# Buffers given back by thirds, a shorter lead at the end, and the k/v closing work moved into the first turn of a graph-transformer layer

## What was changed

The rows-gathered semaphores and the sum's counter are split in three. POOL waits for one third of the old sum before it gathers that third; PE waits for one third of the gather before it sums it; DVE rebuilds a third of the one-hots when that third has been summed. From turn 23 the lead is one tile, so that the edges of tile 48 are summed at the "late" places of turn 23, not at the "soon" ones. The chain that closes the k/v stage becomes pieces of turn 0 (`kv 0` to `kv 2`), with buffers and banks of its own or of the still idle experts, and the splitting of the last two experts' weights becomes two more pieces of turn 0 on ACT and DVE. The order of the other pieces stays.

```diff
-        kvm = two(3584, KH * P).rearrange("p (k c) -> p k c", k=KH)
-        kvmT = two(3840, KH * P).rearrange("p (k c) -> p k c", k=KH)
+        kvm = sb("kvm", [P, KH, P])
+        kvmT = sb("kvmT", [P, KH, P])
...
-        PE_ORDER = ["x_trans", "l1 0", "l1 1", "q", "agg soon 0", "combT", "agg soon 1", "l1 2", "l2 0", "h_trans",
-                    "l1 3", "bias2", "norm", "gin1", "l2 1", "norm2", "agg soon 2", "l2 2", "l1 4", "out 0", "out 1",
+        PE_ORDER = ["x_trans", "l1 0", "l1 1", "q", "kv 0", "agg soon 0", "combT", "agg soon 1", "l1 2", "l2 0",
+                    "h_trans", "kv 1", "l1 3", "bias2", "kv 2", "norm", "gin1", "l2 1", "norm2", "agg soon 2",
...
-                    "l2 3", "l1 5", "agg late 0", "l2 4", "l1 6", "tok_trans", "l1 7", "l2 5", "router", "l2 6",
-                    "l2 7", "agg late 1", "agg late 2"]
+                    "l2 2", "l1 4", "out 0", "out 1", "l2 3", "l1 5", "agg late 0", "l2 4", "l1 6", "tok_trans",
+                    "l1 7", "l2 5", "router", "l2 6", "l2 7", "agg late 1", "agg late 2"]
...
-        PHASES = ((8, 4), (16, 3), (STEPS + 1, 2))
+        PHASES = ((8, 4), (16, 3), (23, 2), (STEPS + 1, 1))
...
+                    if key in ("kv", "late_weights"):
+                        if isinstance(n, int) and n == 0:
+                            once_fn(key, int(arg[0]))
+                        continue
...
+        LATE_W = (9, 10)
+        for hooks in BESIDE.values():
+            hooks[:] = [h for h in hooks if not (h.split()[0] in ("hi", "lo", "load") and int(h.split()[1]) in LATE_W)]
...
                 pool.wait_ge(s_idx[u], r * 16 + 16)
...
-                if not (isinstance(r, int) and r == 0):
-
-                    pool.wait_ge(c_agg.sem, tile - 1)
-                    if not isinstance(r, int):
-                        pool.sem_inc(s_grant, 1)
-                for j in range(J):
-                    gather(u, j, s_gath[u])
+                for part in range(CUTS):
+                    if not (isinstance(r, int) and r == 0):
+
+                        pool.wait_ge(c_cut.sem, (tile - 2) * CUTS + (part + 1))
+                        if not isinstance(r, int):
+                            pool.sem_inc(s_grant, 1)
+                    for j in range(part * JC, (part + 1) * JC):
+                        gather(u, j, s_gath[u][part])
...
-                        pe.wait_ge(s_gath[i], s * (16 * J) + 16 * J)
+                    pe.wait_ge(s_gath[i][part], s * (16 * JC) + 16 * JC)
                     c_hot.wait(pe, s, i * CUTS + part + 1)
                     for j in range(part * JC, (part + 1) * JC):
                         last = chunk_sum(i, j)
-                    if part == CUTS - 1:
-                        last.then_inc(c_agg.sem, 1)
+                    last.then_inc(c_cut.sem, 1)
...
-            pe.wait_ge(s_wlo2, PIECES[-1] - PIECES[EARLY_W])
+            pe.wait_ge(s_wlo2, PIECES[3] - PIECES[EARLY_W])
             pe.wait_ge(s_wrs, 4)
-
-            pe.wait_ge(s_kvx, 7)
-            main_program(pe, PE_ORDER, stage)
+            main_program(pe, PE_ORDER, stage, once)
...
-                        c_agg.wait(dve, s, i - 1)
+                    c_cut.wait(dve, s, (i - 2) * CUTS + part + 1)
                     onehots(i, part * JC, JC).then_inc(c_hot.sem, 1)
```

More of the change, by code:

```diff
@@ L275, in gps_layer @@
         s_dstl = [sem("segment_dst_loaded0"), sem("segment_dst_loaded1")]
-        s_gath = [sem("rows_gathered0"), sem("rows_gathered1")]
+        s_gath = [[sem(f"rows_gathered{u}_{part}") for part in range(CUTS)] for u in range(2)]
         s_grant = sem("gather_granted")
@@ L293, in gps_layer @@
         c_xs, c_xn2 = count("x_loaded", 16), count("xn_loaded", 16)
-        c_xa, c_agg, c_h = count("own_xn_loaded", 16), count("segment_summed", 2), count("h_ready", 2)
+        c_xa, c_cut, c_h = count("own_xn_loaded", 16), count("segment_part_summed", 2 * CUTS), count("h_ready", 2)
         c_hp = count("h_first_part", 2)
@@ L339, in halves @@
             return b[:, :].rearrange("p (t c) -> p t c", t=2)
-        PE_ORDER = ["x_trans", "l1 0", "l1 1", "q", "agg soon 0", "combT", "agg soon 1", "l1 2", "l2 0", "h_trans",
[3 rows of a table removed]
+        PE_ORDER = ["x_trans", "l1 0", "l1 1", "q", "kv 0", "agg soon 0", "combT", "agg soon 1", "l1 2", "l2 0",
[3 rows of a table added]
         ACT_ORDER = ["x_hi", "gelu 0", "loadxs", "gelu_hi 0", "gelu 1", "q_neg", "loadxa soon", "gelu_hi 1", "q_exp",
-                     "comb_hi", "store", "h_hi", "gelu 2", "gelu_hi 2", "spread", "relu", "loadxn", "relu_hi",
-                     "gelu 3", "q_hi", "gelu_hi 3", "gelu 4", "gelu_hi 4", "loadxa late", "gelu 5", "gelu_hi 5",
-                     "tok 0", "tok 1", "gelu 6", "tok_hi", "gelu_hi 6", "gelu 7", "gelu_hi 7", "top_exp"]
+                     "comb_hi", "store", "h_hi", "gelu 2", "gelu_hi 2", "kv 0", "spread", "relu", "loadxn",
+                     "relu_hi", "late_weights 9", "gelu 3", "q_hi", "late_weights 10", "gelu_hi 3", "gelu 4",
+                     "gelu_hi 4", "loadxa late", "gelu 5", "gelu_hi 5", "tok 0", "tok 1", "gelu 6", "tok_hi",
+                     "gelu_hi 6", "gelu 7", "gelu_hi 7", "top_exp"]
         DVE_ORDER = ["x_lo", "hot soon 0", "hot soon 1", "hot soon 2", "gelu_lo 0", "gelu_lo 1", "hot late 0",
[L358 to L361, removed]
+                     "kv 0", "q_features", "comb_lo", "h_lo", "kv 1", "accbias", "x_bias", "recip", "hot late 1",
+                     "gelu_lo 2", "add 0", "add 1", "kv 2", "q_norm", "relu_lo", "late_weights 9", "q_lo",
+                     "late_weights 10", "gelu_lo 3", "add 2", "h soon", "residual 0", "gelu_lo 4", "residual 1",
+                     "scales", "gelu_lo 5", "add 3", "add 4", "hot late 2", "tok_lo", "gelu_lo 6", "add 5",
+                     "gelu_lo 7", "top", "acc", "add 6", "add 7", "weigh", "h late"]
         STAGE = {"a": ("loadxa", "hot", "agg", "h"), "p": ("loadxn",),
@@ L379, in summed_before, with main_program @@
             return max([BESIDE_TILES] + [SUPER * m + lead_of(m) + SUPER for m in range(n)])
-        def main_program(eng, order, stage_fn):
+        def main_program(eng, order, stage_fn, once_fn):
             def step(n, u, tiles):
@@ L561, in indices @@
                 if not (isinstance(r, int) and r == 0):
-                    sp.wait_ge(s_gath[u], r * (16 * J))
-                    sp.sem_inc(s_gate, 1)
+                    for part in range(CUTS):
+                        sp.wait_ge(s_gath[u][part], r * (16 * JC))
+                        sp.sem_inc(s_gate, 1)
                     sp.wait_ge(c_rel.sem, tile - 1)
@@ L912, in _, with once @@
                 act.wait_ge(s_xst[b], 16)
-            act.wait_ge(s_kvy, 2)
-            act.activation(kvwo[:, 0, :, :], halves(ps_g[1]), ACT.Copy).then_inc(s_kvz, 1)
-            main_program(act, ACT_ORDER, stage)
+            act.wait_ge(s_kf, TILES)
+            def once(key, n):
+                if key == "kv":
+                    act.wait_ge(s_kvy, 2)
+                    act.activation(kvwo[:, 0, :, :], halves(ps_l1[1]), ACT.Copy).then_inc(s_kvz, 1)
+                else:
+                    for i in range(2):
+                        weight_beside("hi", n, i)
+            main_program(act, ACT_ORDER, stage, once)
             last = STEPS - 1
@@ L1031, in stage @@
                 if key == "l1":
+                    if isinstance(s, int) and s == 0:
+                        pe.wait_ge(s_wlo2, PIECES[4 if i == NE - 1 else 5 + i] - PIECES[EARLY_W])
                     if i == 0:
@@ L1085, in stage @@
                     c_qf.wait(pe, s, 1)
+                    if isinstance(s, int) and s == 0:
+                        pe.wait_ge(s_kvx, 5)
                     c_hhi.wait(pe, s, 1)
@@ L1106, in stage @@
                     c_qf.wait(pe, s, 1)
+                    if isinstance(s, int) and s == 0:
+                        pe.wait_ge(s_kvx, 7)
                     c_r.wait(pe, s, 1)
@@ L1149, in _, with once @@
             mix_program(pe, mix_tile, lambda key, n, i: None, stage)
[L1150 to L1161, removed]
+            def once(key, n):
+                if n == 0:
+                    for j in range(TILES - 2, TILES):
+                        accumulate_mix(j, j % 2)
+                elif n == 1:
+                    pe.wait_ge(s_kvx, 3)
+                    for k in range(KH):
+                        last = pe.transpose(ps_l1[0][:, k * P:(k + 1) * P], kvm[:, k, :], ident[:, :])
+                    last.then_inc(s_kvy, 1)
+                else:
+                    pe.wait_ge(s_kvx, 6)
+                    pe.wait_ge(s_wo, 16)
+                    for k in range(KH):
+                        last = pe.matmul(halves(ps_l1[1])[:, k, :], kvmT[:, k, :], wo[:, k, :], start=True, stop=True)
+                    last.then_inc(s_kvy, 1)
             pe.wait_ge(s_wlo, PIECES[EARLY_W])
-            pe.wait_ge(s_wlo2, PIECES[-1] - PIECES[EARLY_W])
+            pe.wait_ge(s_wlo2, PIECES[3] - PIECES[EARLY_W])
```

(35 more changed lines are left out.)

## The program it belongs to

```python
xn = _layernorm(x, axis=-1)
# graph branch: sum of the rows of the sources of each node, then a two-layer perceptron
agg = jax.ops.segment_sum(xn[src], dst, num_segments=6250)
h = jax.nn.relu(((1.0 + eps[0]) * xn + agg) @ W1 + b1) @ W2 + b2
# linear attention: 8 heads of 32, feature(x) = elu(x) + 1
q, k = feature(xn @ wq + bq), feature(xn @ wk + bk)
v = xn @ wv + bv
qkv = einsum('blhd,bhde->blhe', q, einsum('blhd,blhe->bhde', k, v))
mix = (qkv / (einsum('blhd,bhd->blh', q, k.sum(1)) + 1e-6)) @ wo + bo
x = x + h + mix
# mixture of experts: 8 experts, the 2 best of a softmax router, exact gelu
tokens = _layernorm(x, axis=-1)
out = x + tokens + sum(combine[:, e] * (gelu(tokens @ w1[e] + b1[e]) @ w2[e] + b2[e]) for e in range(8))
```

## Where the time went without the edit

| | before |
|---|---|
| median of 3 runs | 1324.72 us (1323.26 to 1325.62) |
| profiled execution, its own time | 1327.05 us |
| profiled execution, span | 1325.0 us |
| PE / DVE / ACT / POOL busy | 1160.6 / 965.5 / 697.8 / 869.4 us |
| first and last gather of POOL start at | 73.1 and 1223.1 us |

### One profiled run, no edit

One profiled execution on the slowest core, in us unless ns is written; L12 is line 12 of the kernel. 1 busy time (PEld: TensorE's weight loads), 2 busy tenths in 40 slices (PEclk: granted clock), 3 DMA queues, 4 the chain that ended last, 5 costly groups with the idle time before them and its releaser, 6 DMA issues.

```text
span 1325.0 us, 27013 instructions
## 1 busy us (share of the span) xinstructions
PE 1160.6 (88%) x8398; PEld 1017.0 (77%) x8398; DVE 965.5 (73%) x3368; ACT 697.8 (53%) x1445; POOL 869.4 (66%) x932
## 2 busy tenths in 40 slices
PE   0079995889899898999999989989999899889998
PEld 0067774678789777998789778879897779778898
DVE  7866565686678678788787777777887777778672
ACT  2756562454555455465555454556555645455462
POOL 3367774777777777766777777777577777777000
PEclk9999997899899999999999999999999999999996
DMA  8575643444443444443444444444334444444000
GB/s 259 176 253 178 207 129 92 122 130 122 136 130 113 138 136 122 120 131 113 121 132 129 139 121 131 129 128 129 108 114 139 137 123 120 137 129 123 15 12 12
DMA packets 110048, 170.01 MB, mean 128 GB/s; under 512 B 31481, under 2 KB 81399, under 8 KB 109942
## 3 DMA queue, kind: packets, MB, share of 16 engines
q0 software_dynamic: 42400, 115.71, 29.6%
q10 hardware_dynamic: 32240, 30.37, 7.4%
q1 hardware_dynamic: 35302, 22.70, 5.7%
HBM read 149.51 MB, written 19.20 MB: 127 GB/s over the span
## 4 chain that ended last, share of the span: by engine, by line
PE 54%; POOL 21%; issue 11%; DVE 8%; DMA 4%; ACT 1%; SPq 0%; ACTq 0%; POOLq 0%; DVEq 0%
POOL ring L676 21%; PE bank L1012 18%; PE bank L999 15%; PE bank L933 10%; PE bank L966 4%; PE bank L1025 2%; DMA ring<-table_scratch,idx_stage 2%; PE bank L1125 2%; PE bank L976 1%; DVE onehot L1350 1%; PE bank L1093 1%; DMA lx<-in_x 1%; DVE lstat L1285 1%; DVE ring L1309 1%; PE bank L953 1%
## 5 line engine op out<-in xcount | busy, mean ns | idle before, releaser
L676 POOL DMA_INDIRECT ring<-table_scratch,idx_stage x882 | 845.5, 959 | 328.2 <-issue 286.7
L999 PE MATMUL bank<-tokT,we 128*128 128x256 f32 (+1 forms) x2400 | 326.2, 288 | 0.1
L1012 PE MATMUL bank<-we,wkv 128*128 128x256 f32 (+1 forms) x2352 | 324.2, 290 | 0.6 <-DVE area L1474 0.6
L1012 PEld LDWEIGHTS bank<-we,wkv 128*128 128x128 f32 (+1 forms) x2352 | 299.9, 193 | 7.0 <-issue 0.9
L999 PEld LDWEIGHTS bank<-tokT,we 128*128 128x128 f32 x2400 | 302.1, 192 | 3.9 <-issue 1.0
L933 PE MATMUL bank<-ring,onehot 128*128 128x512 f16 x882 | 230.6, 408 | 50.1 <-DMA ring<-table_scratch,idx_stage 40.1
L822 ACT ACTIVATE bank<-bank,be 128x256 f32<-128x256 f32 (+1 forms) x400 | 159.9, 440 | 200.1 <-PE bank L999 198.8
L1462 DVE SCALAR_TENSOR_TENSOR area<-bank,comb,area 128x256 f32<-128x256 f32 (+1 forms) x392 | 171.3, 478 | 41.0 <-PE bank L1012 36.4
L933 PEld LDWEIGHTS bank<-ring,onehot 128*128 128x128 f16 x882 | 85.7, 103 | 147.0 <-issue 58.6
L1350 DVE TENSOR_SCALAR onehot<-iota_h,dst_rel 128x128 f16<-128x128 f16 x882 | 154.4, 280 | 3.5
L1421 DVE TENSOR_TENSOR wkv<-bank,wkv 128x512 fp32r<-128x512 f32 (+1 forms) x200 | 133.1, 670 | 24.4 <-ACT wkv L829 23.4
(11 more groups left out here) (156 smaller groups left out, 1467.3 us busy)
## 6 DMA issues: line engine op xcount, KB each, us to landing
ring<-table_scratch,idx_stage POOLq DMA_INDIRECT x882
area<-xn_scratch ACTq DMA_DIRECT2D x48, 256.0 KB
table_scratch<-ring SPq DMA_DIRECT2D x12, 512.0 KB, 2.9
xn_scratch<-lx SPq DMA_DIRECT2D x6, 1024.0 KB, 5.6
area<-in_x ACTq DMA_DIRECT2D x24, 256.0 KB
out<-area ACTq DMA_DIRECT2D x24, 256.0 KB
lx<-in_x SPq DMA_DIRECT2D x5, 1024.0 KB, 13.9
stage_w<-in_we ACTq DMA_DIRECT2D x16, 256.0 KB, 3.4
```

The costliest lines, as they stand in the source:

```text
L676: pool.indirect_dma_start(out=ring[:, u, j, :].bitcast(F32), out_offset=None, in_=table_d.bitcast(F32), in_offset=bass.IndirectOffsetOnAxi ...
L999: last = pe.matmul(tokens(halves(bank_), s)[:, half], weight[:, wp, k, half * P:(half + 1) * P], tokens(act_parts[:, ap], s)[:, k], start= ...
L1012: last = pe.matmul(halves(bank_)[0:r, t, :], act_parts[:, ap, k, t * P:t * P + r], weight[:, wp, k, :], start=n == 0, stop=n == len(pairs) ...
```

## Measured

New time over old: 0.9565, so faster.

The changed kernel takes 1266.22 us (1263.24 to 1269.79, 4 runs) where the kernel before takes 1323.99 us (1322.35 to 1325.62, 4 runs) on the same chip: a ratio of 0.9565, with a 95% interval of 0.9529 to 0.9600. It is 58 us faster; 30 us had been forecast.

A forecast was written before the change was run, and what follows sets the result against it. The prediction took POOL's stream of gathers as the bound, with PE close behind. Its terms, -14 - 17 - 4 + 5 = -30 us, gave 1294 us, with a range from 1268 to 1312 us.

The forecast's parts named there:

- those 41.2 us: POOL's 14 waits for PE to free a slot, 41.2 us in all; most were said to reach the end.
- where the lead falls: POOL's other 25 us of waits lie mostly there; thirds let 6 of 18 gathers go early, worth about 17 us.
- PE's 40 us of waits: PE's 18 waits for landed rows, 40.1 us in all; taken as room, so PE isn't yet the limit.
- the shorter lead: At the end, it takes away the wait of 5 us before tile 48's sum; counted as 4 us.
- the start of the turns: From 200 to 300 us POOL loses about 16 us; PE's first sums some 10 us earlier win back 14.
- The added waits on POOL: Two more waits a tile on POOL, 98 in all, at an estimated 0.05 us each: 5 us lost.
- The way to a slower kernel: Each added wait stops POOL's run-ahead, costing half a microsecond: 49 us against 35 won, about 1338 us; chance of slower 0.07.

## Looking back

### Why the prediction was wrong

The direction and the pace-setter (POOL's stream of gathers) were right; the size was not. Forecast were 1294 us and a gain of 30 us, measured were 1266.22 us and 58 us.

The main cause of the measured gain is the handover of the gathered rows by thirds instead of whole tiles, in both directions. With only that undone, so that POOL waited for a tile's whole sum and PE for a tile's whole gather, the kernel took 1306.7 us: 40 of the 58 us. The k/v work and the last two experts' weights put back ahead of the turns cost 11.9 us, the lead of two tiles kept to the end 7.0 us. Since parts overlap, the three need not add up to 58, but they nearly do.

**The step that failed** is the price of that handover: PE's early start was put at nothing. The prediction took "Since POOL's pitch sets the turns, most of those 41.2 us reach the end", and counted for the thirds only what POOL gets back where the lead falls, 17 us. It used PE's 40 us of waits only as room, not as something that the change shortens. But PE's wait was split too: it may begin a tile's sum when the sixth of 18 gathers has landed. With only PE put back to waiting for the whole tile, POOL's last gather started at 1187.9 us (1188.5 in the changed kernel), and the kernel still took 1283.0 us, 16.8 us more: PE came to tile 46 12.2 us later, and to the last tile's experts, the last stretch of the kernel, 10.8 us later. No sum over POOL's waits can show this term, because it lies between the stream's end and the kernel's end.

In the profiled executions the stream ended 34.6 us earlier; the other 22.5 us of 57.1 came behind it, where the forecast had 4, for the shorter lead. Of the 22.5 us, 5.8 lie in the last stretch, which ran at a higher granted clock (0.78, not 0.58); the change touches nothing there and what decides that clock stays open, so this part is counted as luck. Of the other 16.7 us, 7.9 go with the shorter lead (with the lead of two tiles kept, the last stretch began that much later), which leaves about 9 for PE's early start. So the 27 us by which the forecast missed these two executions are about 9 for PE's early start, 9 on POOL's stream, 4 for the lead and 6 for the clock of the last stretch. With only PE put back, its early start measured 10.8 us up to the last stretch and 16.8 us between the medians.

**POOL's own side** was sized too small, though not by much: 14 us at the start of the turns and 17 us at the falls of the lead, less 5 us for added waits, made 26 us, and the last gather started 34.6 us earlier. POOL's waits for PE fell by 37.6 us, nearly all of them. The two sides help each other here: with only POOL put back to waiting for whole sums, its waits were 11.5 us, with both sides put back 33.0 us. A PE that starts a tile early has also freed the slot early: with POOL still waiting for whole sums, PE's start by thirds brought the last gather from 1217.0 to 1197.9 us. The forecast had no term for this either.

**The added waits on POOL**, estimated at 0.05 us each and 5 us in all, cost next to nothing: 882 gathers had 288.2 us of "issue" before them, and 286.7 us before the change. No run shows the 0.05 us; 1.5 us over 94 added waits (not 98, as the first two tiles have none) are at most 0.02 us each. The way to a slower kernel, half a microsecond for each added wait, did not come about.

**The start of the turns** was about right: the first product of turn 0 came 11.2 us earlier where "some 10 us" was forecast, and POOL's wait of 16.1 us there is gone, of which 14 had been counted. With this work put back the kernel lost 11.9 us between the medians, 7.6 us up to the last stretch. **The shorter lead** was undersized: 4 us forecast, one wait of 4.5 us more in the trace when it is undone, and 7.0 us between the medians, since the matmuls behind that wait were slow too (six in 2.74 us, not 1.47, and the next twelve in 2.77, not 1.75).

**The clock** was left out. PE is busy for 17.5 us less with the same matmuls. In the kernel with only PE put back, PE stood still for 4.05 us before a third of a sum, and those six matmuls then took 2.72 us; in the changed kernel, after 2.99 us, they took 1.47 us. The granted clock was 0.50 in the first six and 1.00 in the second. A wait on a gather can so be paid twice. The Trainium skill, "TensorE: Matmul & The Clock Gate", section "HAM oscillation — how this bites in real kernels", describes this: a wait for a DMA between groups of matmuls can lower the clock, and the next group starts at half rate. The traces here agree for the 4.05 us wait, but the length of the wait alone did not decide it: where the 2.99 us of the changed kernel were followed by 1.47 us, a wait of 2.97 us elsewhere in the same execution was followed by six such matmuls in 2.74 us:

```profile
752.04 2.74 PE L950 MATMUL bank<-ring,onehot 128*128 128x512 f16 x6 [2.97 <-DMA ring<-table_scratch,idx_stage]
```

Of the 17.5 us, 6.1 lie in the last stretch (PE busy 25.18 us before, 19.08 after); how the other 11.4 divide was not tried.

### What to carry to other kernels

Where two engines hand a ring of two slots back and forth, a wait in one direction feeds one in the other: here POOL's waits were 33.0 us with both sides whole and 11.5 us once PE alone started by thirds. When such a handover is split into parts, price both directions, and ask what the consumer does between the producer's last piece and the end, since that stretch is in no wait of the producer. Cutting one side alone gives a part of the gain (here undoing either side cost 16 to 17 us between the medians and 11 us up to the last stretch, undoing both 40 us by either measure).

### What the runs showed of the hardware

POOL's gathers kept one pitch where they did not wait: 946 ns busy and 0.30 us of "issue", also across a boundary between thirds with its own wait that was already met (starts at 1127.60 and 1128.85 us in the changed kernel). The profile's end of a gather isn't its landing: in the changed kernel's chain the landing follows 3.69 us after the start of a gather that is busy for 0.95 us:

```profile
1135.13 3.69 DMA ring<-table_scratch,idx_stage
```

The Trainium skill, "Perfetto Trace Analysis", section "DMA Instruction — SWDGE (GPSIMD)", says why the two differ: the reported end is that of writing the descriptors, not of moving the data. The trace agrees with that.

The last stretch, the experts of the last tile, took between 20 and 33 us for the same 122 matmuls; in the four executions shown it was the shorter, the higher the granted clock. Windows from the same transpose to the end of the span, with PE's clock as the third figure from the right, first of the kernel with whole-tile handover on both sides (this window opens 0.25 us early and holds one matmul more), then of the one with it on POOL's side only, of the kernel before, and of the changed kernel:

```profile
1282.80:1303.90 21.10, 14.74 (x123) 13.95 (x122) 7.16 (x21) 6.53 (x22) 0.00 (x0) 0.98 0.06 18
```

```profile
1253.60:1286.20 32.60, 26.57 (x122) 25.83 (x122) 7.22 (x20) 6.48 (x22) 0.00 (x0) 0.56 0.04 12
```

```profile
1294.30:1325.00 30.70, 25.18 (x122) 24.55 (x122) 7.05 (x18) 6.30 (x22) 0.00 (x0) 0.58 0.04 13
```

```profile
1243.00:1267.90 24.90, 19.08 (x122) 18.26 (x122) 6.99 (x18) 6.33 (x22) 0.00 (x0) 0.78 0.05 16
```

So 5.8 us (30.7 less 24.9) of the 57.1 us between the two profiled executions lie in this stretch. The change touches nothing in it, and what decides its clock stays open. Up to it the profiled executions differ by 51.3 us (1294.3 to 1243.0); with whole tiles on both sides the loss up to it is 40.1 us, as the medians say, and with whole tiles on one side 10.7 or 10.8 us, where the medians say 16 to 17 us. A difference of a few microseconds between two kernels can be the clock of this stretch alone.
